# A graph layer's attention probabilities transposed by TensorE instead of by DMA, and the side work placed anew

## The chip, the core and the metric

The kernel runs on one core of a Trainium2 chip. The metric is the device time of one execution in microseconds (us). The engines named below are TensorE (PE, matrix products), ScalarE (ACT), VectorE (DVE), GpSimd (POOL) and SyncE (SP, which here only issues DMAs). Each engine works through its own instruction list in order; between engines, semaphores order the work.

## The reference

128 graphs of 128 nodes with 256 features, float32, go through two residual layers. Both start with a layer norm and a ReLU.

```python
# layer 0: three GRU rounds over the graph
A = (adj != 0)
for i in range(3):
    m = einsum('bnd,de->bne', h, weight[i])
    aggr = einsum('bst,bsd->btd', A, m)
    h = gru_cell(aggr, h, w_ih, w_hh, b_ih, b_hh)   # sigmoid r, z; tanh n
x = x + h
# layer 1: graph attention, one head
h = relu(layernorm(x)); Wh = h @ W.T
s1, s2 = Wh @ a1, Wh @ a2
e = leaky_relu(s1[:, :, None] + s2[:, None, :], 0.2); e = where(adj == 0, -inf, e)
x = x + softmax(e) @ Wh
```

## The kernel before

Four graphs form a group, two groups (a = 0 and a = 1) form a pair, and there are 16 pairs. A GRU state is kept transposed (features on the partitions) in tiles of 128 x 512: two feature chunks (c = 0, 1) of 4 x 128 nodes. Every float32 product is done as three float16 products (high by high, high by low, low by high), so most tiles exist as a `_hi` and a `_lo` part. The high part is written by ACT, the low part by DVE.

The program runs through **slots**. A pair has 6 slots, slot number = 2 * layer + group, and a slot has 8 **steps**, `hn0 r0 in0 z0 hn1 r1 in1 z1`: for each feature chunk the four gate products of the GRU, 6, 12, 6 and 12 matmuls of 512 columns. Each gate has one PSUM bank (`hn_bank`, `r_bank`, `in_bank`, `z_bank`), and PE can only start a gate once ACT or DVE has read the bank's former contents. After the gate of a step comes side work, taken from the table `SIDE[(slot, step)]` of line 59. The same table drives all engines, so an entry such as `("gather", 1, 1, -1)` at (5, 1) puts PE's, ACT's and DVE's part of "gather, group 1, half 1, of the pair before" behind their part of step 1 of slot 5. The last field is a pair offset: the attention of a pair runs during the slots of the next pair, and the layer norm of the next pair (`stats_gnn`, `apply_gnn`, `split_gnn` with offset 1) runs ahead. What remains for the last pair stands in `TAIL`, after all slots. The last pair uses `LAST_SLOT_SIDE` in slot 5, and side work for a pair that does not exist is left out.

The side work that the change touches is the attention of one group:

- `dots`: DVE forms the two dot products of each node (`s12`), four instructions for each half.
- `scores`: PE transposes the second ones into a bank (4 transposes of 128 x 128), DVE adds, applies the leaky ReLU and the mask and takes the row maximum, 6 instructions in a row.
- `softmax`: ACT takes 4 exponentials, each with its row sum.
- `split_probs`: ACT and DVE write the probabilities' high and low float16 parts into `prob_s`; DVE also forms the row factors, 3 small instructions.
- `probs_transpose`: SP starts a DMA transpose of `prob_s` into `pt_s`.
- `gather` (two halves): PE multiplies with the transposed probabilities (12 matmuls of 128 columns), ACT and DVE split the result into `vt_hi`, `vt_lo`. The halves use `s_bank` and `w_bank`.
- `attend` (two halves): PE multiplies with the layer's weights (12 matmuls of 256 columns), DVE scales and adds into `x_out`. The halves use `s_bank` and `w_bank`.

`scores` uses `t_bank`, which it shares with the residual's transposes. `update` is DVE's three instructions for the new state, `split_state` ACT's and DVE's float16 split of it (`ht_s`), `neighbours` the product with the adjacency matrix through `nb_bank`, split by ACT (`nb_hi`) and DVE (`nb_lo`). The layer norm's factors are computed by POOL in ten small instructions between DVE's `stats_gnn` and ACT's `apply_gnn`.

Of the kernel before, what the change touches and what calls it, by code (L numbers as in the profile page):

```python
# [38 lines left out]
P = 128  # L39
# [62 lines left out]
    (1, 6): [("scores", 0, -1)],  # L102
    (3, 6): [("scores", 1, -1)],
    (4, 1): [("softmax", 1, -1)],
# [24 lines left out]
        ("dots", 1, 1), ("split_probs", 0), ("probs_transpose", 0), ("scores", 1), ("gather", 0, 0), ("gather", 0, 1),  # L129
        ("softmax", 1), ("attend", 0, 0), ("split_probs", 1), ("probs_transpose", 1), ("attend", 0, 1), ("store", 0), ("gather", 1, 0),  # L130
# [34 lines left out]
def graph_blocks(nc, x, adj, weight, w_ih, w_hh, b_ih, b_hh, att_w, att_a, out):  # L165
# [5 lines left out]
    with ctx:  # L171
# [441 lines left out]
        prob_s = sb("prob_s", [P, 2, GROUP, P], F16)  # L613
        pt_s = sb("pt_s", [P, 2, GROUP, P], F16)
# [28 lines left out]
        gather_done, s2_done, attend_done = sem("gather_done"), sem("s2_done"), sem("attend_done")  # L643
        pt_landed = [sem(f"pt_landed{a}") for a in range(2)]
# [4 lines left out]
        u_hi_ready, vt_hi_ready, prob_ready, prob_hi_ready = (sem("u_hi_ready"), sem("vt_hi_ready"),  # L649
                                                               sem("prob_ready"), sem("prob_hi_ready"))  # L650
# [4 lines left out]
        u_lo_ready, vt_lo_ready, prob_lo_ready = sem("u_lo_ready"), sem("vt_lo_ready"), sem("prob_lo_ready")  # L655
# [28 lines left out]
        with nc.Block() as block:  # L684
            @block.sync
            def _(sp):
# [35 lines left out]
            def _(pe):  # L722
# [42 lines left out]
                def scores(p, a):  # L765
# [285 lines left out]
```

## Time and profile before

| what | value |
|---|---|
| runs | 1824.46, 1824.98, 1825.68 us; median 1824.98 us |
| profiled execution | its own time 1824.46 us, of which the span of instructions 1822.6 us |
| PE busy | 1779.6 us, 98% of the span |
| DVE busy | 1417.3 us, 78% |
| ACT busy | 1022.5 us, 56% |
| POOL busy | 354.7 us, 19% |
| granted TensorE clock, mean | 0.991 of full speed |
| DMA | 128.87 MB, mean 71 GB/s |
| chain that ended last | PE 96%, DVE 1%, issue 1% |

The span is the time from the first to the last instruction. A PE matmul of 512 columns is shown with a duration of 379 ns, but the next one starts about 215 ns after it: matmuls are pipelined, so what one costs on a full PE is the distance between starts, not its duration. An idle time in brackets is that of the engine just before the instruction, with what ended it.

### The profile page before, as it was taken

How to read it: one execution, taken by the hardware profiler on the slowest of the kernel's cores; microseconds unless marked ns; L12 is line 12 of the kernel's file. 1: busy time of each engine (PE TensorE's matmuls, PEld its weight loads, DVE VectorE, ACT ScalarE, POOL GpSimd, SP SyncE). 2: the span in 40 equal slices, each digit the busy share in tenths (PEclk: the TensorE clock that was granted, in tenths of full speed). 3: DMA queues.
4: the chain of work that ended last, by engine and by line, in shares of the span. 5: the costliest groups of instructions: out<-in, count | busy, mean ns of one | idle time of the engine just before them, and what ended most of it. 6: DMA issues, size and time to landing. Idle time of an engine off the chain costs nothing.

```text
span 1822.6 us, 32181 instructions
## 1 busy us (share of the span) xinstructions
PE 1779.6 (98%) x10492; PEld 945.1 (52%) x10492; DVE 1417.3 (78%) x2801; ACT 1022.5 (56%) x1822; POOL 354.7 (19%) x778
## 2 busy tenths in 40 slices
PE   6999999999999999999999999999999999999993
PEld 5444555545555454555545555454555545555552
DVE  6667788787887877788787887877788787887866
ACT  5556556555555555556555555555556555555552
POOL 1022130311303122130311303122130311303100
PEclk9999999999999999999999999999999999999997
DMA  3322332323323223322323324223322323323221
GB/s 104 76 64 65 70 75 58 90 66 69 87 40 104 57 59 91 69 75 58 89 66 68 87 39 105 57 60 90 69 75 58 88 67 68 88 39 88 41 69 41
DMA packets 325789, 128.87 MB, mean 71 GB/s; under 512 B 241280, under 2 KB 325760, under 8 KB 325760
## 3 DMA queue, kind: packets, MB, share of 16 engines
q1 hardware_dynamic: 325760, 128.50, 30.0%
q8 instruction: 16, 0.26, 0.1%
q14 instruction: 13, 0.11, 0.0%
HBM read 52.96 MB, written 16.78 MB: 38 GB/s over the span
## 4 chain that ended last, share of the span: by engine, by line
PE 96%; DVE 1%; issue 1%; ACT 0%; POOL 0%; DVEq 0%; POOLq 0%; ACTq 0%
PE z_bank L320 27%; PE r_bank L320 27%; PE hn_bank L320 14%; PE in_bank L320 14%; PE s_bank L320 3%; PE w_bank L320 3%; PE nb_bank L334 2%; PE nb_bank L335 2%; PE t_bank L762 2%; PE t_bank L776 1%; ACT relu_att L272 0%; DVE dot_terms L947 0%; PE nb_bank L320 0%; ACT u_hi L858 0%; DVE stats_att L250 0%
## 5 line engine op out<-in xcount | busy, mean ns | idle before, releaser
L837 ACT ACTIVATE n_out<-n_pre,bih 128x512 f32<-128x512 f32 x192 | 138.0, 719 | 238.9 <-DVE n_pre L901 238.6
L320 PE MATMUL hn_bank<-ht_s,wh_hi 128*128 128x512 f16 x768 | 228.4, 379 | 1.7 <-PEq L428 1.7
L846 ACT ACTIVATE ht_s<-ht 128x512 f16<-128x512 f32 x128 | 80.6, 630 | 264.5 <-DVE ht L917 264.5
L320 PE MATMUL r_bank<-ht_s,wh_hi 128*128 128x512 f16 x768 | 228.5, 379 | 0.0
L320 PE MATMUL z_bank<-ht_s,wh_hi 128*128 128x512 f16 x768 | 228.4, 379 | 0.0
L353 DVE TENSOR_TENSOR nb_lo<-nb_bank,nb_hi 128x512 f16<-128x512 f32 x192 | 131.1, 683 | 84.1 <-ACT nb_hi L349 84.0
L896 DVE SCALAR_TENSOR_TENSOR n_pre<-tanh_r,hn_b 128x512 f32<-128x512 f32 x192 | 146.3, 762 | 62.9 <-ACT tanh_r L832 59.0
L297 POOL TENSOR_TENSOR ln_gnn<-stats_gnn 128x4 f32<-128x4 f32 x32 | 18.6, 582 | 893.2 <-DVE stats_gnn L250 893.2
L832 ACT ACTIVATE tanh_r<-r_bank,b_rz,down 128x512 f32<-128x512 f32 x192 | 147.2, 767 | 65.9 <-PE r_bank L320 65.7
L827 ACT ACTIVATE hn_b<-hn_bank,b_hn,down 128x512 f32<-128x512 f32 x192 | 147.9, 770 | 57.0 <-PE hn_bank L320 57.0
L910 DVE SCALAR_TENSOR_TENSOR diff<-ht,n_out 128x512 f32<-128x512 f32 x192 | 132.0, 687 | 38.8 <-ACT n_out L837 38.5
L841 ACT ACTIVATE tanh_z<-z_bank,b_rz,down 128x512 f32<-128x512 f32 x192 | 146.8, 765 | 26.2 <-PE z_bank L320 26.2
L923 DVE SCALAR_TENSOR_TENSOR ht_s<-ht,ht_s 128x512 f16<-128x512 f32 x128 | 88.6, 692 | 89.0 <-ACT ht_s L846 89.0
L914 DVE SCALAR_TENSOR_TENSOR diff<-tanh_z,diff 128x512 f32<-128x512 f32 x192 | 133.6, 696 | 15.7 <-ACT tanh_z L841 9.2
L320 PE MATMUL r_bank<-nb_hi,wi_hi 128*128 128x512 f16 x384 | 145.7, 379 | 0.0
L320 PE MATMUL r_bank<-ht_s,wh_lo 128*128 128x512 f16 x384 | 145.5, 379 | 0.0
L320 PE MATMUL r_bank<-nb_lo,wi_hi 128*128 128x512 f16 x384 | 145.5, 379 | 0.0
L320 PE MATMUL r_bank<-nb_hi,wi_lo 128*128 128x512 f16 x384 | 145.5, 379 | 0.0
L320 PE MATMUL in_bank<-nb_hi,wi_hi 128*128 128x512 f16 x384 | 145.5, 379 | 0.0
L320 PE MATMUL in_bank<-nb_lo,wi_hi 128*128 128x512 f16 x384 | 145.5, 379 | 0.0
L320 PE MATMUL in_bank<-nb_hi,wi_lo 128*128 128x512 f16 x384 | 145.5, 379 | 0.0
L320 PE MATMUL z_bank<-ht_s,wh_lo 128*128 128x512 f16 x384 | 145.5, 379 | 0.0
(190 smaller groups left out, 3939.4 us busy)
## 6 DMA issues: line engine op xcount, KB each, us to landing
x_in<-in_x_dram SPq DMA_DIRECT2D x32, 512.0 KB, 3.8
x_res<-in_x_dram SPq DMA_DIRECT2D x32, 512.0 KB, 4.0
out_dram<-x_out SPq DMA_DIRECT2D x32, 512.0 KB, 5.2
adj_in<-in_adj_dram SPq DMA_DIRECT2D x32, 256.0 KB, 4.0
adj_att<-in_adj_dram SPq DMA_DIRECT2D x32, 256.0 KB, 4.3
h_s<-ht_s SPq DMA_TRANSPOSE x128, 3.0
ht_s<-h_s SPq DMA_TRANSPOSE x64, 3.2
raw_ih<-in_L_gnn_w_ih_dram SPq DMA_DIRECT2D x2, 384.0 KB, 3.7
```

The source lines that it names most:

```text
L320: last = nc.tensor.matmul(bank_ap, w, d, start=start and i == 0, stop=stop and i == len(todo) - 1)
L334: nc.tensor.matmul(block_ap, h_s[a][:, c, 0, b, :], adj_s[a][:, b, :], start=True, stop=False)
L353: nc.vector.tensor_tensor(nb_lo[a][:, c, :], nb_bank[:], nb_hi[a][:, c, :], ALU.subtract).then_inc(nb_lo_ready, 1)
L827: nc.scalar.activation(hn_b[c][:], hn_bank[:], ACT.Identity, bias=b_hn[:, c:c + 1], scale=down_gate).then_inc(hn_ready, 1)
L832: nc.scalar.activation(tanh_r[c][:], r_bank[:], ACT.Tanh, bias=b_rz[:, c:c + 1], scale=down_half).then_inc(tanh_r_ready, 1)
L837: nc.scalar.activation(n_out[c][:], n_pre[c][:], ACT.Tanh, bias=bih[:, 4 + c:5 + c]).then_inc(n_ready, 1)
L841: nc.scalar.activation(tanh_z[c][:], z_bank[:], ACT.Tanh, bias=b_rz[:, 2 + c:3 + c], scale=down_half).then_inc(tanh_z_ready, 1)
L846: nc.scalar.activation(ht_s[layer % 2][a][:, c, 0, :], ht[a][:, c, :], ACT.Copy, scale=HSCALE).then_inc(ht_hi_ready, 1)
L896: nc.vector.scalar_tensor_tensor(n_pre[c][:], tanh_r[c][:], 1.0, hn_b[c][:], ALU.add, ALU.mult).then_inc(rn_ready, 1)
L910: nc.vector.scalar_tensor_tensor(diff[c][:], ht[a][:, c, :], 1.0 / HSCALE if layer == 0 else 1.0, n_out[c][:], ALU.mult, ALU.subtract).the ...
L914: nc.vector.scalar_tensor_tensor(diff[c][:], tanh_z[c][:], 1.0, diff[c][:], ALU.add, ALU.mult).then_inc(zdiff_ready, 1)
L923: nc.vector.scalar_tensor_tensor(ht_s[q][a][:, c, 1, :], ht[a][:, c, :], HSCALE, ht_s[q][a][:, c, 0, :], ALU.mult, ALU.subtract).then_inc( ...
```

## The change

The DMA transpose of the probabilities and the stage `split_probs` are gone. `probs_transpose` is now a stage of PE, ACT and DVE: PE transposes the float32 probabilities into `s_bank` (4 transposes for a group), ACT writes the high part `pt_hi` from that bank and DVE the low part `pt_lo`, after the three small row instructions.

The banks are assigned anew. Inside the slots `scores`, the probabilities' transposes and both halves of `gather` use `s_bank`, both halves of `attend` use `w_bank`. `gather`'s second half so waits until DVE has written `vt_lo` of the first half, and `attend`'s second half until DVE has written `x_out` of the first.

The side table changes for the attention stages: `scores` 0 from (1, 6) to (2, 1), `softmax` 0 from (2, 1) to (2, 3), the probabilities' transposes of group 0 to (2, 6); `dots` of group 1 from (2, 1) and (2, 3) to (3, 2) and (3, 4), `scores` 1 from (3, 6) to (4, 0), `softmax` 1 from (4, 1) to (4, 2), the transposes of group 1 to (4, 5). The places of `gather` and `attend` stay.

```diff
-    (2, 1): [("softmax", 0, -1), ("dots", 1, 0, -1)],
-    (2, 2): [("neighbours", 1, 1, 0, 0), ("split_probs", 0, -1), ("probs_transpose", 0, -1)],
-    (2, 3): [("dots", 1, 1, -1)],
+    (2, 1): [("scores", 0, -1)],
+    (2, 2): [("neighbours", 1, 1, 0, 0)],
+    (2, 3): [("softmax", 0, -1)],
...
+    (2, 6): [("probs_transpose", 0, -1)],
...
         def scores_bank(p, a):
-            return (s_bank, hn_bank)[a] if after_gates(p) else t_bank
+            return hn_bank if after_gates(p) and a == 1 else s_bank
 
         def gather_bank(p, half):
-            return (s_bank, r_bank if after_gates(p) else w_bank)[half]
+            return r_bank if after_gates(p) and half == 1 else s_bank
 
         def attend_bank(p, half):
-            return (z_bank, nb_bank)[half] if after_gates(p) else (s_bank, w_bank)[half]
+            return (z_bank, nb_bank)[half] if after_gates(p) else w_bank
...
-                def probs_transpose(p, a):
-                    sp.wait_ge(prob_lo_ready, per_group(p, a))
...
+                def probs_transpose(p, a):
+                    pe.wait_ge(prob_ready, per_group(p, a))
+                    for b in range(GROUP):
+                        last = nc.tensor.transpose(s_bank[:, b * P:(b + 1) * P], prob[:, b, :], ident[:])
+                    last.then_inc(probs_t_done, 1)
...
                 def gather(p, a, half):
                     n = per_chunk(p, a, half)
                     pe.wait_ge(u_lo_ready, per_group(p, a))
-                    pe.wait_ge(pt_landed[a], per_load(p))
+                    pe.wait_ge(pt_lo_ready, per_group(p, a))
...
-                    elif not after_gates(p):
-                        wait_reached(pe, out_ready, n - 2 + (half == 0))
-                    else:
-                        pe.wait_ge(sum_ready, per_group(p, a))
+                    elif half == 1:
+                        pe.wait_ge(vt_lo_ready, n - 1)
...
-                def split_probs(p, a):
-                    act.wait_ge(prob_ready, per_group(p, a))
...
-                    nc.scalar.activation(prob_s[:, 0], prob[:], ACT.Copy, scale=PSCALE).then_inc(prob_hi_ready, 1)
+                def probs_transpose(p, a):
+                    act.wait_ge(probs_t_done, per_group(p, a))
+                    wait_reached(act, gather_done, per_chunk(p, a, 0) - 1)
+                    nc.scalar.activation(pt_hi[:].rearrange("p b t -> p (b t)"), s_bank[:], ACT.Copy,
+                                         scale=PSCALE).then_inc(pt_hi_ready, 1)
...
-                    dve.wait_ge(prob_hi_ready, n)
-                    nc.vector.scalar_tensor_tensor(prob_s[:, 1], prob[:], PSCALE, prob_s[:, 0], ALU.mult,
-                                                   ALU.subtract).then_inc(prob_lo_ready, 1)
+                    dve.wait_ge(pt_hi_ready, n)
+                    nc.vector.scalar_tensor_tensor(pt_lo[:].rearrange("p b t -> p (b t)"), s_bank[:], PSCALE,
+                                                   pt_hi[:].rearrange("p b t -> p (b t)"), ALU.mult,
+                                                   ALU.subtract).then_inc(pt_lo_ready, 1)
```

First place: DVE at the end of slot 1 and in slot 2. Before, the six instructions of `scores` 0 (from `prob<-adj_att` to `minus_max`) stand at the end of slot 1, ahead of `u_lo`.

```order
L901 SCALAR_TENSOR_TENSOR n_pre<-in_bank,down,n_pre 128x512
L957 TENSOR_SCALAR prob<-adj_att 128x512
L961 TENSOR_TENSOR score<-t_bank,s 128x512
L965 SCALAR_TENSOR_TENSOR score<-score 128x512
L969 TENSOR_TENSOR score<-score,prob 128x512
L971 TENSOR_REDUCE row_max<-score 128x4
L973 TENSOR_SCALAR minus_max<-row_max 128x4
L939 REGISTER_ALU
L941 SCALAR_TENSOR_TENSOR u_lo<-relu_att,u_hi 128x1024
```

In the changed program DVE does them in slot 2, behind `n_pre` of step r0 and ahead of `n_pre` of step in0 and of `nb_lo`.

```order
L882 SCALAR_TENSOR_TENSOR n_pre<-tanh_r,hn_b 128x512
L943 TENSOR_SCALAR prob<-adj_att 128x512
L947 TENSOR_TENSOR score<-s_bank,s 128x512
L951 SCALAR_TENSOR_TENSOR score<-score 128x512
L955 TENSOR_TENSOR score<-score,prob 128x512
L957 TENSOR_REDUCE row_max<-score 128x4
L959 TENSOR_SCALAR minus_max<-row_max 128x4
L887 SCALAR_TENSOR_TENSOR n_pre<-in_bank,down,n_pre 128x512
L350 REGISTER_ALU
L351 TENSOR_TENSOR nb_lo<-nb_bank,nb_hi 128x512
```

The four dot products that stood at this point of slot 2 have moved to slot 3.

Second place: ACT in slot 2, before. The exponentials (`prob,row_sum`) stand behind `tanh_r` of step r0, and the high part `prob_s` behind `nb_hi`.

```order
L846 ACTIVATE ht_s_1<-ht 128x512
L832 ACTIVATE tanh_r<-r_bank,b_rz,down 128x512
L863 ACTIVATE prob,row_sum<-score,minus_max 128x128 x4
L348 REGISTER_ALU
L349 ACTIVATE nb_hi<-nb_bank 128x512
L162 ISA
L873 ACTIVATE prob_s<-prob 128x512
L837 ACTIVATE n_out<-n_pre,bih 128x512
L841 ACTIVATE tanh_z<-z_bank,b_rz,down 128x512
L827 ACTIVATE hn_b<-hn_bank,b_hn,down 128x512
```

The same stretch of ACT in the changed program.

```order
L833 ACTIVATE ht_s_1<-ht 128x512
L819 ACTIVATE tanh_r<-r_bank,b_rz,down 128x512
L346 REGISTER_ALU
L347 ACTIVATE nb_hi<-nb_bank 128x512
L824 ACTIVATE n_out<-n_pre,bih 128x512
L828 ACTIVATE tanh_z<-z_bank,b_rz,down 128x512
L851 ACTIVATE prob,row_sum<-score,minus_max 128x128 x4
L814 ACTIVATE hn_b<-hn_bank,b_hn,down 128x512
```

The exponentials now stand behind `n_out` and `tanh_z` of step z0.

Third place: PE between in1 and z1 of slot 2, in the changed program, where the new transposes stand.

```order
L318 MATMUL in_bank<-nb_lo,wi_hi 128x512
L318 MATMUL in_bank<-nb_hi,wi_lo 128x512
L766 MATMUL s_bank<-ident,prob 128x128 x4
L318 MATMUL z_bank<-ht_s_0,wh_hi 128x512 x2
L318 MATMUL z_bank<-ht_s_0,wh_lo 128x512
```

Before, `z_bank` follows `in_bank` directly at this place.

## Rows read from the trace of the kernel before

**Rows 1.** Windows: length, busy (count) of PE, PEld, DVE, ACT, POOL; clock, DMA, GB/s
```profile
170.00:500.00 330.00, 330.00 (x1958) 174.43 (x1957) 261.96 (x518) 189.25 (x338) 67.39 (x144) 1.00 0.31 72
1770.00:1800.00 30.00, 13.02 (x65) 7.26 (x63) 22.14 (x63) 11.82 (x24) 6.83 (x22) 0.71 0.14 44
```
**Rows 2.** Timeline, PE, slot 1, between in1 and z1: start, us, what [idle before]
```profile
608.17 0.60 PE L776 MATMUL t_bank<-ident,s 128*128 128x128 f32 x4
608.60 0.38 PE L320 MATMUL z_bank<-ht_s,wh_hi 128*128 128x512 f16 x1
```
**Rows 3.** Groups by line, PE: busy us, mean ns of one, idle before
```profile
L776 PE MATMUL t_bank<-ident,s 128*128 128x128 f32 x120 | 18.0, 273 | 0.0
```
**Rows 4.** Timeline, DVE, end of slot 1 and slot 2
```profile
615.19 1.23 DVE L941 SCALAR_TENSOR_TENSOR u_lo<-relu_att,u_hi 128x1024 f16<-128x1024 f32 x1
...
620.50 0.42 DVE L947 CUSTOM_DVE_ANT_0 dot_terms<-relu_att,c 128x256 f32<-128x256 f32 x1
...
621.88 0.75 DVE L901 SCALAR_TENSOR_TENSOR n_pre<-in_bank,down,n_pre 128x512 f32<-128x512 f32 x1
622.54 0.68 DVE L353 TENSOR_TENSOR nb_lo<-nb_bank,nb_hi 128x512 f16<-128x512 f32 x1
```
**Rows 5.** Timeline, ACT, end of slot 1 and slot 2
```profile
613.12 1.04 ACT L858 ACTIVATE u_hi<-relu_att 128x1024 f16<-128x1024 f32 x1
...
619.71 0.39 ACT L863 ACTIVATE prob<-score,minus_max 128x128 f32<-128x128 f32 x1
...
621.25 0.58 ACT L349 ACTIVATE nb_hi<-nb_bank 128x512 f16<-128x512 f32 x1
...
622.66 0.72 ACT L837 ACTIVATE n_out<-n_pre,bih 128x512 f32<-128x512 f32 x1 [0.32 <-DVE n_pre L901]
...
623.95 0.77 ACT L827 ACTIVATE hn_b<-hn_bank,b_hn,down 128x512 f32<-128x512 f32 x1
```
**Rows 6.** Timeline, PE, slot 2: neighbours at step r1, and z1
```profile
623.29 0.22 PE L334 MATMUL nb_bank<-adj_s,h_s 128*128 128x128 f16 x1
...
625.04 0.38 PE L320 MATMUL z_bank<-ht_s,wh_hi 128*128 128x512 f16 x1
```
**Rows 7.** Timeline, DVE, slots 3 to 5: scores of group 1, x_out, statistics, vt_lo
```profile
646.12 0.42 DVE L957 TENSOR_SCALAR prob<-adj_att 128x512 f32<-128x512 int32 x1
...
649.45 0.88 DVE L1001 SCALAR_TENSOR_TENSOR x_out<-w_bank,row_scale,x_res 128x256 f32<-128x256 f32 x2
...
655.75 0.69 DVE L353 TENSOR_TENSOR nb_lo<-nb_bank,nb_hi 128x512 f16<-128x512 f32 x1 [0.48 <-ACT nb_hi L349]
656.36 0.22 DVE L978 TENSOR_SCALAR row_live<-row_max,down 128x4 f32<-128x4 f32 x1
...
657.38 1.40 DVE L250 BATCH_NORM_STATS2 stats_gnn<-x_in 128x6 f32<-128x256 f32 x4
...
671.14 0.69 DVE L990 SCALAR_TENSOR_TENSOR vt_lo<-s_bank,vt_hi 128x512 f16<-128x512 f32 x1 [0.74 <-ACT vt_hi L878]
```
**Rows 8.** Timeline, PE: hn0 of slot 4; both gather halves' places in slot 5
```profile
648.70 0.38 PE L320 MATMUL hn_bank<-ht_s,wh_hi 128*128 128x512 f16 x1
...
670.12 0.28 PE L320 MATMUL w_bank<-pt_s,u_hi 128*128 128x128 f16 x2
...
672.09 0.27 PE L320 MATMUL s_bank<-wa_hi,vt_hi 128*128 128x256 f16 x1
```
**Rows 9.** Timeline, ACT, slot 4: the layer norm of the next pair
```profile
664.02 2.08 ACT L272 ACTIVATE relu_gnn<-x_in,ln_gnn 128x256 f32<-128x256 f32 x4 [2.23 <-POOL ln_gnn L314]
```
**Rows 10.** Timeline, PE, the tail after the last gate
```profile
1782.78 1.09 PE L762 MATMUL t_bank<-ident,ht 128*128 128x128 f32 x4 [3.09 <-DVE x_res L935]
...
1802.32 0.37 PE L320 MATMUL s_bank<-pt_s,u_hi 128*128 128x128 f16 x2 [3.17 <-issue]
...
1812.39 0.27 PE L320 MATMUL s_bank<-pt_s,u_hi 128*128 128x128 f16 x2 [3.94 <-issue]
```

More of the change, by code:

```diff
@@ L73 @@
     (2, 0): [("update", 1, 0, 1, 0), ("split_state", 1, 1, 1, 0), ("transpose", 1, 1, 1, 0)],
-    (2, 1): [("softmax", 0, -1), ("dots", 1, 0, -1)],
-    (2, 2): [("neighbours", 1, 1, 0, 0), ("split_probs", 0, -1), ("probs_transpose", 0, -1)],
-    (2, 3): [("dots", 1, 1, -1)],
+    (2, 1): [("scores", 0, -1)],
+    (2, 2): [("neighbours", 1, 1, 0, 0)],
+    (2, 3): [("softmax", 0, -1)],
     (2, 4): [("update", 0, 1, 0, 0), ("split_state", 0, 2, 0, 0), ("transpose", 0, 2, 0, 0)],
     (2, 5): [("neighbours", 1, 1, 1, 0)],
+    (2, 6): [("probs_transpose", 0, -1)],
     (3, 0): [("update", 0, 1, 1, 0), ("split_state", 0, 2, 1, 0), ("transpose", 0, 2, 1, 0)],
     (3, 1): [("gather", 0, 0, -1)],
-    (3, 2): [("neighbours", 0, 2, 0, 0)],
+    (3, 2): [("neighbours", 0, 2, 0, 0), ("dots", 1, 0, -1)],
     (3, 3): [("gather", 0, 1, -1)],
-    (3, 4): [("update", 1, 1, 0, 0), ("split_state", 1, 2, 0, 0), ("transpose", 1, 2, 0, 0)],
+    (3, 4): [("update", 1, 1, 0, 0), ("split_state", 1, 2, 0, 0), ("transpose", 1, 2, 0, 0), ("dots", 1, 1, -1)],
     (3, 5): [("attend", 0, 0, -1), ("neighbours", 0, 2, 1, 0)],
     (3, 7): [("attend", 0, 1, -1)],
-    (4, 0): [("update", 1, 1, 1, 0), ("split_state", 1, 2, 1, 0), ("transpose", 1, 2, 1, 0),
+    (4, 0): [("update", 1, 1, 1, 0), ("split_state", 1, 2, 1, 0), ("transpose", 1, 2, 1, 0), ("scores", 1, -1),
              ("load_att", 0, 0), ("store", 0, -1)],
-    (4, 2): [("neighbours", 1, 2, 0, 0), ("split_probs", 1, -1), ("probs_transpose", 1, -1)],
+    (4, 2): [("neighbours", 1, 2, 0, 0), ("softmax", 1, -1)],
     (4, 3): [("stats_gnn", 0, 1)],
     (4, 4): [("update", 0, 2, 0, 0)],
-    (4, 5): [("apply_gnn", 0, 1), ("neighbours", 1, 2, 1, 0)],
+    (4, 5): [("probs_transpose", 1, -1), ("apply_gnn", 0, 1), ("neighbours", 1, 2, 1, 0)],
     (4, 6): [("split_gnn", 0, 1), ("first_transpose", 0, 0, 1), ("first_transpose", 0, 1, 1)],
@@ L128 @@
         ("dots", 0, 1), ("scores", 0), ("apply_att", 1), ("split_att", 1), ("softmax", 0), ("dots", 1, 0),
-        ("dots", 1, 1), ("split_probs", 0), ("probs_transpose", 0), ("scores", 1), ("gather", 0, 0), ("gather", 0, 1),
-        ("softmax", 1), ("attend", 0, 0), ("split_probs", 1), ("probs_transpose", 1), ("attend", 0, 1), ("store", 0), ("gather", 1, 0),
+        ("dots", 1, 1), ("probs_transpose", 0), ("scores", 1), ("gather", 0, 0), ("gather", 0, 1),
+        ("softmax", 1), ("attend", 0, 0), ("probs_transpose", 1), ("attend", 0, 1), ("store", 0), ("gather", 1, 0),
         ("gather", 1, 1), ("attend", 1, 0), ("attend", 1, 1), ("store", 1)]
@@ L612, in graph_blocks @@
         prob = sb("prob", [P, GROUP, P], F32)
-        prob_s = sb("prob_s", [P, 2, GROUP, P], F16)
-        pt_s = sb("pt_s", [P, 2, GROUP, P], F16)
+        pt_hi = sb("pt_hi", [P, GROUP, P], F16)
+        pt_lo = sb("pt_lo", [P, GROUP, P], F16)
         row_max = sb("row_max", [P, GROUP], F32)
@@ L642, in graph_blocks @@
         res_t_done = sem("res_t_done")
-        gather_done, s2_done, attend_done = sem("gather_done"), sem("s2_done"), sem("attend_done")
-        pt_landed = [sem(f"pt_landed{a}") for a in range(2)]
+        gather_done, s2_done, probs_t_done, attend_done = (sem("gather_done"), sem("s2_done"), sem("probs_t_done"),
+                                                       sem("attend_done"))
         hn_ready, tanh_r_ready, n_ready, tanh_z_ready = (sem("hn_ready"), sem("tanh_r_ready"), sem("n_ready"),
@@ L806, in attend @@
                         pe.wait_ge(nb_lo_ready, per_gate(p, 1, LAYERS - 1, 1))
-                    elif after_gates(p):
-                        pe.wait_ge(out_ready, n - 2)
+                    else:
+                        wait_reached(pe, out_ready, n - 2 if after_gates(p) else n - 1)
                     for i in range(2):
@@ L817, in _ @@
                     "residual": residual, "neighbours": lambda *which: neighbours_pe(pe, *which), "gather": gather,
-                    "scores": scores, "attend": attend})
+                    "scores": scores, "probs_transpose": probs_transpose, "attend": attend})
             @block.scalar
@@ L861, in softmax @@
                     act.wait_ge(minus_max_ready, per_group(p, a))
+                    wait_reached(act, probs_t_done, per_group(p, a) - 1)
                     for b in range(GROUP):
@@ L1011, in _ @@
                     "neighbours": lambda *which: neighbours_dve(dve, *which), "gather": gather, "scores": scores,
-                    "split_probs": split_probs, "attend": attend})
+                    "probs_transpose": probs_transpose, "attend": attend})
             @block.gpsimd
```

35 lines of the change are left out of this document (8 added, 27 removed).

## The prediction, made before the changed kernel ran

> **What bounds the kernel now.** I read the windows first, then the timelines of PE, DVE and ACT side by side over one pair, then the tail. In the window from 170 to 500 us PE is busy for all of the 330 us at a granted clock of 1.00, while DVE works for 262 and ACT for 189 [rows 1]. So inside the slots every added PE microsecond lengthens the kernel, and a microsecond taken off DVE, ACT or the DMA queue gives back nothing. Only in the tail does PE stand still: in the window from 1770 to 1800 it works for 13 of 30 us, at a clock of 0.71 [rows 1]. The second thing to see is how late the other engines run. The low part `nb_lo` of slot 2 ends at 622.54 + 0.68 = 623.22, and PE starts the next product in the same bank at 623.29 [rows 4, 6]. There is no reserve at that place, although PE shows no idle time.
>
> **The change, part by part.** I name slots by number and give before's times for the pair whose slot 2 starts near 611 us.
>
> *The added transposes.* Four float32 transposes of the same shape stand in PE's timeline from 608.17 to 608.60, so they cost 0.43 us [rows 2]. The transposes of `scores` only move. New are four for each of 32 groups; 30 groups (2 x 15) are done inside slots: 30 x 0.43 = 12.9 us. The two in the tail are counted there. The row of the group shows a mean duration of 273 ns for one transpose [rows 3], four of which would be 1.09 us if nothing overlapped; the starts say otherwise.
> The Trainium skill, page "TensorE: Matmul & The Clock Gate", Part 4 (PE-mode transpose), gives about 275 ns for a 128 x 128 transpose in one kernel's context. The duration in this trace agrees, but as a cost on a full PE the distance between starts decides; with the page's figure as the cost, 128 of them would be 128 x 0.275 = 35 us, an estimate.
>
> *What goes.* The DMA transposes and SP's part go; no PE time inside the slots depends on them, so this is worth nothing there. ACT's `prob_s` copy and DVE's subtraction are replaced by the same two with `s_bank` as source. Both engines have idle time overall, so I count 0; the order is what matters.
>
> *Slot 2, a new wait.* DVE no longer does `scores` 0 before `u_lo`. `u_lo` then only waits for `u_hi`, which ends at 613.12 + 1.04 = 614.16 [rows 5]. It starts at about 614.2 instead of 615.19 [rows 4]: DVE is 0.98 us earlier there. But then `scores` 0 stands where half the dots of group 1 stood. The dots took 621.88 - 620.50 = 1.38 us [rows 4]; the six instructions of `scores` take 649.45 - 646.12 = 3.33 us [rows 7], 1.95 more. `n_pre` of in0 and `nb_lo` behind it come 1.95 - 0.98 = 0.97 us later, so `nb_lo` ends at 624.2. PE arrives at its `neighbours` at the same 623.29 as before, since 0.43 us of transposes left slot 1 and 0.43 came into slot 2. So PE waits about 0.9 us there. Next, ACT: `n_out` starts at 622.66 + 0.97 = 623.63, `n_out` and `tanh_z` take 623.95 - 622.66 = 1.29 us, and only then come the exponentials, which took 621.25 - 619.71 = 1.54 us [rows 5]. They end at about 626.5. PE reaches the new transposes where z1 stood, at 625.04 [rows 6]. From there it must wait for the exponentials, in all 1.46 us (the 0.9 us at `neighbours` are part of it). Queued behind the transposes on PE is z1 and everything after it. I take 0.9 us, not 1.46, because the other new wait (below) gives DVE and ACT back some of their lag before the next slot 2: an estimate, nearer the full value than nothing. Bounds: 0.4 and 1.5. 15 pairs have this place: 13.5 us.
>
> *Slots 4 and 5, a second new wait.* The second half of `gather` 1 at (5, 1) now uses the bank of the first half and waits for its `vt_lo`. PE reaches this place at 670.12 [rows 8]; `vt_lo` of the first half ends at 671.14 + 0.69 = 671.83 [rows 7]. Before, the other bank hid that: PE needed this `vt_lo` only at 672.09 [rows 8], 0.26 us later. In the changed kernel PE comes 0.86 us later (the probabilities' transposes of group 1, and `scores` 1 moved behind hn0 of slot 4). So with everything else unchanged it waits 671.83 - 670.98 = 0.85 us. But the chain to that `vt_lo` starts later as well. It runs from DVE's statistics (657.38) over POOL to ACT's `relu_gnn` (664.02), behind which ACT has `nb_hi`, `n_out`, `tanh_z` and `vt_hi` in its queue [rows 7, 9]. Measured from hn0 of slot 4 (648.70 [rows 8]), the statistics start at +8.68 us. In the changed kernel DVE's `x_out` no longer waits behind `scores`, but only for PE's `attend`, which ends where slot 4 begins: it can start about 0.55 us earlier than its 649.45. The row factors and the old subtraction, 657.38 - 656.36 = 1.02 us, no longer stand before the statistics. Some idle time in that stretch closes up, since DVE is then the late one (0.48 us before `nb_lo` at 655.75, about 0.7 us with what is around it). Against these 2.3 us stand the 3.33 us of `scores` 1, now at (4, 0) [rows 7]: the statistics come 1.0 us later. So PE waits 0.85 + 1.0 = about 1.8 us. Bounds: 0.85 and, if POOL's ten instructions run slower beside a fuller DVE, 2.6. It happens in pairs that have a next pair's layer norm in slot 4 and a former pair's attention: 14 x 1.8 = 25.2 us.
>
> *Other shared banks.* `attend` 1 at (5, 2) and (5, 3) share `w_bank`, but `neighbours`, z0 and residual lie between them, over 3 us of PE work; `gather` 0 and `attend` 0 are two steps apart. I count 0; if DVE were too late there too, it would appear as the upper bounds above.
>
> *The tail.* PE waits 3.17 and 3.94 us for the landed transposes of the last two groups [rows 10], 7.1 together. Both go. In exchange PE does two sets of transposes, which cost about 1.09 us each at the lower clock found there [rows 10]: 7.1 - 2.2 = 4.9, so -5.0 us. Bounds -3 and -7.
>
> *The sum*, against the profiled execution's own 1824.46 us (span 1822.6 and 1.9 around it; it is 0.5 below the median): 12.9 + 13.5 + 25.2 - 5.0 = +46.6, 1871 us. With all bounds low: 12.9 + 6 + 11.9 - 7 = +24, 1848; all high: 12.9 + 22.5 + 36.4 - 3 = +69, 1893.
>
> **The rivals.**
>
> *Only the matmuls.* DVE and ACT make up their lag, PE waits nowhere new: 12.9 - 5.0 = +7.9, 1832 us. For it: DVE idles for 68 of the 330 us in the window [rows 1], and each wait of PE shortens the next. Against it: the 0.85 us at the second gather follows from two times of the trace, without any assumption on order.
>
> *The clock falls.* A wait of PE is followed by a stretch at 1.2 instead of 2.4 GHz. In the tail four transposes after 3.09 us of idling take 1.09 us instead of 0.60 [rows 2, 10]. If the gather and the in0 behind the wait in slot 5 (670.12 to 672.09, 1.97 us [rows 8]) ran at the lower level, they would take 1.97 us more in each of 14 pairs: 14 x 1.97 = 27.6 on top of the forecast, 1899 us. Against it: the waits I expect are below 2 us.
>
> *One after another.* Transposes that do not overlap cost 1.09 instead of 0.43 us: 30 x 0.66 = 19.8 more, 1891 us. Against it: rows 2.
>
> *Not slower: the tail gives it back.* Its place is the last 50 us, where PE idles most. If the loop waits stay away, both waits of 7.1 us vanish with the transposes hidden behind ACT's and DVE's work, and, with fewer pauses, the 13.02 us of work between 1770 and 1800 run at the full clock instead of at 0.71 (0.29 x 13.02 = 3.8) [rows 1], the sum is 12.9 - 7.1 - 3.8 = +2.0, 1826 us. It decides from the point at which the tail saves over 9.3 us and no slot has a wait. Against it: behind the gather in the tail DVE has its own queue.
>
> **How the numbers follow.** Forecast 0.67, of its own range 1849 to 1890; only the matmuls 0.11; the clock falls 0.11; one after another 0.04; not slower 0.05; anything else 0.02. The range for 8 in 10 is 1841 to 1895: it takes in the forecast's bounds and the transposes one after another, and leaves out the two cases below it and most of the clock's. A measurement of this kernel can tell about 0.2% (3.6 us) from no change. Faster by more: 0.02. Within it: 0.06 (the last rival at +2.0, and a little of the unknown rest). Slower: 0.92.
>
> **What would show it.** The transposes `s_bank<-ident,prob`: starts 0.43 us per four, 30 times. In the waits of PE: an entry of `s_bank` transposes (and `nb_bank`) waiting for ACT's `prob` or DVE's `nb_lo` in slot 2, about 0.9 us a pair, and one of `s_bank` waiting for `vt_lo`, about 1.8 us a pair, 14 times; a window like 170 to 500 then shows PE busy for only 97 to 98%. A clock of 1.00 there refutes the clock rival. In the tail the two waits of rows 10 are gone. The forecast is wrong if PE is still busy without a gap inside the slots, or if the waits sit at other banks.

## The result, and the profile after

The changed kernel takes 1865.9 us (median of 4 runs, 1865.6 to 1868.0), the kernel before 1825.3: slower by a ratio of 1.0225, with a 95% interval of 1.0207 to 1.0243. The forecast was 1871. The profiled execution has a span of 1864.6 us against 1822.6.

The windows of the slots come first. Rows of the changed kernel, same columns as [rows 1]:

```profile
170.00:500.00 330.00, 323.15 (x1920) 171.17 (x1917) 254.84 (x507) 183.34 (x326) 62.15 (x137) 1.00 0.28 65
500.00:1000.00 500.00, 491.07 (x2913) 259.21 (x2912) 387.59 (x763) 279.65 (x498) 91.47 (x200) 1.00 0.26 63
```

Where PE had been busy for 330 of 330 us [rows 1], it now works for 323.2: 97.9%, at a granted clock still of 1.00. PE has gaps inside the slots, and the clock does not suffer from them.

Next come the waits of PE: what PE did next and where, what it waited for, us in total, how often, the longest. In the changed kernel:

```profile
PE s_bank L318 <- DVE vt_lo L977: 22.8, 14, 1.8
PE s_bank L766 <- ACT prob L851: 12.1, 16, 5.5
PE hn_bank L759 <- DVE s L933: 1.4, 1, 1.4
PE z_bank L318 <- DVE vt_lo L977: 2.1, 2, 1.4
PE nb_bank L332 <- DVE nb_lo L351: 1.4, 2, 1.2
```

The first row is the second half of `gather` behind the shared bank: 14 times, 1.6 us each. Of the second row one wait of 5.5 us is in the tail; the other 15, 6.6 us in all, are the new transposes in slot 2, waiting for the exponentials. Neither row exists before.

PE's timeline of one pair shows both places and the part that the list of waits does not show:

```profile
637.37 0.38 PE L318 MATMUL r_bank<-nb_hi,wi_lo 128*128 128x512 f16 x1
637.84 0.23 PE L332 MATMUL nb_bank<-adj_s,h_s 128*128 128x128 f16 x1
...
639.38 0.38 PE L318 MATMUL in_bank<-nb_hi,wi_lo 128*128 128x512 f16 x1
640.20 0.66 PE L766 MATMUL s_bank<-ident,prob 128*128 128x128 f32 x4 [0.44 <-ACT prob L851]
640.69 0.59 PE L318 MATMUL z_bank<-ht_s,wh_hi 128*128 128x512 f16 x2
...
685.76 0.38 PE L318 MATMUL r_bank<-nb_hi,wi_lo 128*128 128x512 f16 x1
687.71 0.22 PE L318 MATMUL s_bank<-pt_hi,u_hi 128*128 128x128 f16 x1 [1.57 <-DVE vt_lo L977]
```

A 512-column matmul is followed by the next after 0.215 us. From 637.37 to 637.84 there are 0.47, so 0.25 us are lost at `neighbours`; from 639.38 to 640.20 there are 0.82, 0.61 lost at the transposes; from 685.76 to 687.71 there are 1.95, 1.74 lost at the gather. The bracket shows less each time (0.44, 1.57), because it counts from the modelled end of the last matmul. For a loss on a full PE the distance between starts is the measure.

The tail has become shorter. Rows of the changed kernel that answer to [rows 10]:

```profile
1844.25 1.11 PE L766 MATMUL s_bank<-ident,prob 128*128 128x128 f32 x4 [5.51 <-ACT prob L851]
1846.74 1.12 PE L759 MATMUL hn_bank<-ident,s 128*128 128x128 f32 x4 [1.37 <-DVE s L933]
1852.98 0.60 PE L766 MATMUL s_bank<-ident,prob 128*128 128x128 f32 x4
1855.22 0.22 PE L318 MATMUL s_bank<-pt_hi,u_hi 128*128 128x128 f16 x1 [0.33 <-DVE pt_lo L970]
```

Of the 3.94 us of the second wait 0.33 are left, and the 3.17 us of the first are gone altogether.

To separate the parts, every profiled execution is divided at two instructions: the first matmul into `hn_bank` (start of the slots) and the last matmul into `z_bank` (end of the slots). For the kernel before:

```profile
40.50 0.59 PE L320 MATMUL hn_bank<-ht_s,wh_hi 128*128 128x512 f16 x2 [1.68 <-PEq L428]
...
1778.88 0.38 PE L320 MATMUL z_bank<-nb_hi,wi_lo 128*128 128x512 f16 x1
```

And for the changed kernel:

```profile
40.63 0.59 PE L318 MATMUL hn_bank<-ht_s,wh_hi 128*128 128x512 f16 x2 [1.68 <-PEq L426]
...
1828.05 0.38 PE L318 MATMUL z_bank<-nb_hi,wi_lo 128*128 128x512 f16 x1
```

| kernel | slots start | slots, us | tail, us | median, us |
|---|---|---|---|---|
| before | 40.5 | 1738.4 | 43.7 | 1825.3 |
| changed | 40.6 | 1787.4 | 36.6 | 1865.9 |
| e1 two banks | 41.6 | 1771.8 | 38.3 | 1853.2 |
| e2 scores 0 early | 40.7 | 1774.8 | 36.5 | 1853.8 |
| e3 both of these | 40.6 | 1749.0 | 37.0 | 1830.2 |
| e4 scores 1 early | 40.9 | 1763.6 | 36.5 | 1842.7 |
| e11 scores 0 and 1 early | 42.2 | 1749.3 | 37.0 | 1829.6 |
| e6 before, shared banks | 42.5 | 1757.8 | 44.2 | 1844.8 |
| e7 before, tail on PE | 41.8 | 1738.6 | 37.1 | 1819.7 |
| e8 as e7, dots moved | 40.3 | 1735.7 | 36.7 | 1815.0 |
| e5 all sets doubled | 42.2 | 1798.9 | 39.1 | 1879.0 |
| e9 group 1 doubled | 43.2 | 1787.3 | 36.5 | 1871.5 |
| e10 group 0 doubled | 42.3 | 1795.4 | 38.5 | 1878.0 |

So the change costs 49.0 us inside the slots and gives back 7.2 in the tail: 41.8 of the 42.0 by which the span grew. The start of the slots moves between 40.3 and 43.2 us with no pattern in what was changed, so what stands before it is kept out of the comparisons. The tail moves too, with the granted clock: e1 (38.3 us) and e10 (38.5) run the changed kernel's program there, at a mean clock of 0.69 and 0.68 against its 0.75. A difference of 1 to 2 us in the tail says nothing by itself.

### The profile page after: what moved, and what is told of

Its sections match the earlier page's. It is cut to its first block, busy times and chain, and to the rows that moved or that the text cites. A ratio compares the mean times of both kernels' runs of the same rounds, so it can differ in the third digit from the quotient of the medians.

```text
span 1864.6 us, 32405 instructions
## 1 busy us (share of the span) xinstructions
PE 1797.0 (96%) x10620; PEld 958.6 (51%) x10620; DVE 1420.2 (76%) x2801; ACT 1028.3 (55%) x1822; POOL 346.5 (19%) x778
## 4 chain that ended last, share of the span: by engine, by line
issue 58%; POOL 13%; DVE 9%; PE 8%; ACT 7%; DMA 3%; POOLq 1%; ACTq 0%; DVEq 0%; SPq 0%
DMA ht_s<-h_s 3%; PE z_bank L318 3%; PE r_bank L318 2%; POOL ln_gnn L310 2%; DVE n_pre L887 2%; POOL ln_att L310 2%; ACT relu_gnn L270 2%; DVE dot_terms L933 1%; PE hn_bank L318 1%; ACT tanh_r L819 1%; PE in_bank L318 1%; ACT relu_att L270 1%; DVE stats_att L248 1%; ACT u_hi L845 1%; POOL ln_att L306 1%
## 5 line engine op out<-in xcount | busy, mean ns | idle before, releaser
L295 POOL TENSOR_TENSOR ln_gnn<-stats_gnn 128x4 f32<-128x4 f32 x32 | 12.9, 404 | 901.9 <-DVE stats_gnn L248 901.9
L347 ACT ACTIVATE nb_hi<-nb_bank 128x512 f16<-128x512 f32 x192 | 113.0, 589 | 82.9 <-PE nb_bank L333 82.9
```

The source lines that it names most:

```text
L347: nc.scalar.activation(nb_hi[a][:, c, :], nb_bank[:], ACT.Copy).then_inc(nb_hi_ready, 1)
```

## The experiments

My theory: inside the slots the change costs (a) PE time for 30 sets of transposes, (b) a wait in slot 2, because `scores` and the exponentials of group 0 now stand too late in DVE's and ACT's lists, and (c) a wait in slot 5, because `gather`'s halves share a bank whose reader is at the end of the next pair's layer norm; (b) and (c) are coupled. The rivals: the transposes alone cost the time; the bank alone causes (c), wherever `scores` stands.

**e1, two banks.** The banks of before inside the slots, with the waits that this needs (`scores` waits for the `x_out` of the last attend that used `s_bank`).

```diff
         def gather_bank(p, half):
-            return r_bank if after_gates(p) and half == 1 else s_bank
+            return (s_bank, r_bank if after_gates(p) else w_bank)[half]
         def attend_bank(p, half):
-            return (z_bank, nb_bank)[half] if after_gates(p) else w_bank
+            return (z_bank, nb_bank)[half] if after_gates(p) else (s_bank, w_bank)[half]
```

> The changed kernel with the banks of before inside the slots: gather's and attend's halves use s_bank and w_bank, so the second half of gather no longer waits for vt_lo of the first. Theory (PE waits for a shared bank at the end of a layer-norm chain): the 14 waits of 1.6 to 1.7 us for vt_lo vanish. If the two new waits are coupled (the wait in slot 5 gives DVE and ACT back 0.6 us of their lag before the next slot 2), the wait in slot 2 grows from about 0.85 to about 1.45 us, and the time is 1866 - 24 + 9 = 1851 us; if they only add up, 1842 us. Rival (the transposes on PE and nothing else cost the time): stays at 1866 us.

Measured: 1853.2 us (ratio to before 1.0153, 1.0136 to 1.0170), the slots 15.6 us shorter than in the changed kernel. PE's waits in this kernel:

```profile
PE s_bank L766 <- ACT prob L851: 12.1, 16, 5.5
PE nb_bank L332 <- DVE nb_lo L351: 11.9, 16, 1.2
PE s_bank L759 <- DVE s L933: 5.0, 1, 5.0
```

and slot 2 in its timeline:

```profile
633.50 0.38 PE L318 MATMUL r_bank<-nb_hi,wi_lo 128*128 128x512 f16 x1
634.52 0.23 PE L332 MATMUL nb_bank<-adj_s,h_s 128*128 128x128 f16 x1 [0.65 <-DVE nb_lo L351]
...
636.06 0.38 PE L318 MATMUL in_bank<-nb_hi,wi_lo 128*128 128x512 f16 x1
636.88 0.66 PE L766 MATMUL s_bank<-ident,prob 128*128 128x128 f32 x4 [0.45 <-ACT prob L851]
```

The row of `vt_lo` waits is gone, and a row of 11.9 us for `nb_lo` has come. In starts: 0.81 us are lost at `neighbours` of slot 2 (0.25 in the changed kernel) and 0.60 at the transposes, 1.41 us together where the changed kernel loses 0.86. The coupling is as expected: PE's wait in slot 5 gives DVE and ACT 0.55 us of their lag back, and without it the same 0.55 us return as a wait in the next slot 2. Here the two waits do not add up.

**e2, scores 0 early.** `scores` and `softmax` of group 0 at before's places.

```diff
+    (1, 6): [("scores", 0, -1)],
-    (2, 1): [("scores", 0, -1)],
+    (2, 1): [("softmax", 0, -1)],
-    (2, 3): [("softmax", 0, -1)],
```

> The changed kernel with scores of group 0 back at (1, 6) and its softmax back at (2, 1); all else as changed. Theory: the waits of slot 2 (for nb_lo and for ACT's exponentials, 0.85 us a pair, 15 pairs) vanish, the waits for vt_lo in slot 5 stay or grow a little: 1866 - 13 = 1853 us. Rival (transposes alone): 1866 us.

Measured: 1853.8 us (1.0155, 1.0138 to 1.0172), the slots 12.6 us shorter. The waits of slot 2 are gone (of the row for `prob` only the 5.5 us of the tail remain), and those for `vt_lo` have grown a little:

```profile
PE s_bank L318 <- DVE vt_lo L977: 24.0, 14, 1.9
```

**e3, both.** Two banks and `scores` 0 early.

> Both edits in the changed kernel: two banks for gather and attend, and scores and softmax of group 0 early. Theory: PE has no gap left inside the slots, so the time is that of before plus 30 sets of transposes at 0.43 us (12.9), less the 3 us of small losses of before in slots 2 and 3, less 7 us of tail: 1825 + 12.9 - 3 - 7 = 1828 us. Rival (transposes alone): 1866 us. Rival (other contention remains): something between.

Measured: 1830.2 us (1.0029, 1.0016 to 1.0042). PE has no gap left in the slots:

```profile
170.00:500.00 330.00, 330.00 (x1970) 176.18 (x1969) 260.74 (x516) 188.73 (x336) 66.51 (x144) 1.00 0.28 67
```

The slots are 1749.0 - 1738.4 = 10.6 us longer than before's. That is the price of 30 sets of transposes (12.9 us at 0.43) less small losses of before, 2.3 us by this difference and 2.7 to 2.8 where they are counted below. The rival "transposes alone" falls: of the 49.0 us in the slots 10.6 are left without the two waits, the waits make up the other 38.4, and each of the two is switched off by its own edit.

**e4, scores 1 early.** `scores` of group 1 back at (3, 6) and its `softmax` at (4, 1); the banks stay shared.

```diff
+    (3, 6): [("scores", 1, -1)],
-    (4, 0): [..., ("scores", 1, -1), ...],
+    (4, 1): [("softmax", 1, -1)],
-    (4, 2): [("neighbours", 1, 2, 0, 0), ("softmax", 1, -1)],
+    (4, 2): [("neighbours", 1, 2, 0, 0)],
```

> The changed kernel with scores of group 1 back at (3, 6) and its softmax at (4, 1). Theory: the statistics of the next pair's layer norm come 1.0 us earlier against hn0 of slot 4, so the wait for vt_lo falls from about 1.7 to about 0.8 us in 14 pairs: 1866 - 13 = 1853 us. Rival (the bank alone sets the wait, the order of scores 1 does not matter): 1866 us.

Measured: 1842.7 us (1.0094, 1.0077 to 1.0111), the slots 23.8 us shorter: more than I expected, the whole wait for `vt_lo` is gone although the bank is shared. The layer norm's statistics show why. In the changed kernel, PE's hn0 of slot 4 is at 663.68 and DVE's statistics at:

```profile
673.44 1.39 DVE L248 BATCH_NORM_STATS2 stats_gnn<-x_in 128x6 f32<-128x256 f32 x4
```

In e4 the same two are:

```profile
657.56 0.38 PE L320 MATMUL hn_bank<-ht_s,wh_hi 128*128 128x512 f16 x1
...
665.43 1.39 DVE L250 BATCH_NORM_STATS2 stats_gnn<-x_in 128x6 f32<-128x256 f32 x4
```

So the statistics start +9.76 us after hn0 in the changed kernel, +8.68 before [rows 7, 8] and +7.87 in e4. I had set e4 equal to before, and forgotten that in both new kernels the row factors and the low part of the probabilities no longer stand ahead of the statistics (the 1.02 us of [rows 7]); that these are the 0.81 us is argued, no run moved them alone. What counts is where the chain ends. In e4:

```profile
678.63 0.69 DVE L979 SCALAR_TENSOR_TENSOR vt_lo<-s_bank,vt_hi 128x512 f16<-128x512 f32 x1 [0.74 <-ACT vt_hi L866]
...
679.20 0.38 PE L320 MATMUL r_bank<-nb_hi,wi_lo 128*128 128x512 f16 x1
679.46 0.22 PE L320 MATMUL s_bank<-pt_hi,u_hi 128*128 128x128 f16 x1
```

and in the changed kernel:

```profile
686.87 0.69 DVE L977 SCALAR_TENSOR_TENSOR vt_lo<-s_bank,vt_hi 128x512 f16<-128x512 f32 x1 [0.74 <-ACT vt_hi L864]
```

`vt_lo` ends at 679.32 in e4, 0.10 us before PE is free (679.20 + 0.215), and at 687.56 in the changed kernel, 1.58 us after (685.76 + 0.215). The reserve of e4 is tiny. The rival "the bank alone, wherever `scores` stands" falls: with the shared bank, moving `scores` 1 takes the wait away. The opposite, that the place of `scores` 1 alone makes the wait, falls by e1: there it stands late, the banks are two, and the wait is gone as well. Unlike e1, e4 leaves the losses of slot 2 as they were (0.87 us a pair). So a wait that goes does not always return elsewhere: it returned where the edit left DVE as late as it was, and did not where the edit made DVE earlier.

**e6, shared banks alone.** The kernel before, with only the bank assignment of `gather` and `attend` and its waits taken from the change.

```diff
         def gather_bank(p, half):
-            return (s_bank, r_bank if after_gates(p) else w_bank)[half]
+            return r_bank if after_gates(p) and half == 1 else s_bank
         def attend_bank(p, half):
-            return (z_bank, nb_bank)[half] if after_gates(p) else (s_bank, w_bank)[half]
+            return (z_bank, nb_bank)[half] if after_gates(p) else w_bank
```

> The kernel before (DMA transposes, its own side table, scores in t_bank) with one part of the change alone: both halves of gather in s_bank, both halves of attend in w_bank, with the changed kernel's waits. Theory: PE arrives at gather's second half at 670.12 and vt_lo of the first ends at 671.83, so a wait of 1.6 to 1.7 us in 14 pairs; about 0.2 us of it come back where PE then runs later in slots 2 and 3 (the small losses of before): 1825 + 24 - 3 = 1846 us. Rival (the wait comes from moving scores 1, not from the bank): 1825 us.

Measured: 1844.8 us (1.0106, 1.0090 to 1.0121), the slots 19.4 us longer.

```profile
679.55 0.27 PE L320 MATMUL s_bank<-pt_s,u_hi 128*128 128x128 f16 x2 [1.41 <-DVE vt_lo L990]
```

In starts the loss is about 1.57 us, 14 times (22.3 us in all), less 2.8 us of before's small losses in slot 3, which are gone here. With before's table the shared bank alone costs 19 us although `scores` 1 stands early, with the table of e4 nothing: the place of `scores` 1 is not the whole answer either. Counted from hn0 of slot 4, PE is free for the gather at +21.42 and `vt_lo` ends at +22.85 in e6, in most pairs; in e4 it is +21.86 and +21.77. Of the 1.5 us between the two, 0.44 are PE's later arrival, 0.66 the earlier statistics, and 0.42 the shorter way from the statistics' end to `relu_gnn` (5.10 against 4.68 us, see the last section). What decides is whether `vt_lo` is late, and in before the second bank hid that by 0.26 us.

**e11, both scores early.** The changed kernel with the edits of e2 and e4, banks shared.

> The changed kernel with scores and softmax of both groups at the places of before, banks as changed (shared). Theory (a shared bank costs only where its reader is late; with scores 1 early the reader is on time, as in the run with scores 1 alone early): both waits vanish, 1866 - 12.7 - 24 = 1829 us, the same as with two banks and scores 0 early (1830). Rival (scores 0 and 1 early bring back the lag of slots 2 and 3, so a wait for vt_lo or nb_lo returns): 1835 us or more.

Measured: 1829.6 us (1.0024, 1.0014 to 1.0034), the slots 1749.3 us, as in e3. Two different repairs end at the same bound, PE's own work.

**e5, e9, e10, transposes twice.** Each set of four transposes issued a second time, same result: all sets (e5), those of group 1 inside the slots (e9), those of group 0 inside the slots (e10).

```diff
-                    for b in range(GROUP):
-                        last = nc.tensor.transpose(s_bank[:, b * P:(b + 1) * P], prob[:, b, :], ident[:])
+                    for again in range(2):
+                        for b in range(GROUP):
+                            last = nc.tensor.transpose(s_bank[:, b * P:(b + 1) * P], prob[:, b, :], ident[:])
```

> The changed kernel with each set of four probabilities' transposes issued twice (same result). Theory: in slot 2 the set stands behind PE's wait for the exponentials, so each extra set costs its 0.43 us, 15 times = 6.5 us; in slot 4 it stands ahead of the wait for vt_lo and is swallowed by it (14 of 15 times); the tail gains about 1 us: 1866 + 7.5 = 1873 us. Rival (PE is full, each extra set costs 0.43 us): 1866 + 14 = 1880 us. Rival (transposes cost their full 0.27 us each): 1866 + 34 = 1900 us.

Measured: 1879.0 us (1.0290, 1.0275 to 1.0306). I had expected that slot 5's wait swallows the extra sets of group 1; the time is that of the rival. So I ran the groups apart.

> The changed kernel with the probabilities' transposes of group 1 issued twice inside the slots (15 extra sets, same result). PE reaches the vt_lo wait of slot 5 0.44 us later in 14 pairs. Theory A (the wait swallows it): 1866 us, the waits for vt_lo fall from 22.8 to 17 us. Theory B (the chain from the statistics to vt_lo gets later too, since POOL's instructions fall beside other DVE instructions: 5.2 instead of 4.9 us from statistics to relu_gnn in the run with all sets doubled): the waits fall to 20 to 21 us and the time is 1866 + 4 = 1870 us. Theory C (nothing is swallowed): 1866 + 6.6 = 1872.5 us.

Measured: 1871.5 us (1.0253, 1.0239 to 1.0267), but the slots take 1787.3 us, the same as in the changed kernel with its 1787.4. The waits of e9:

```profile
PE s_bank L318 <- DVE vt_lo L978: 15.8, 14, 1.1
```

They are 7.0 us shorter than the changed kernel's: in most pairs the loss in starts falls by the set's own 0.44 us, from 1.73 to 1.29. In the slots theory A holds: the wait swallows the extra work entirely. Of the median's 5.6 us the profiled execution (1868.8) shows 2.6 before the slots start, where nothing was changed (43.2 against 40.6; 1.5 of it is PE's wait for the load into `raw_w`, 2.0 against 0.5 us), and none in the slots; for the other executions this stays open.

> The changed kernel with the probabilities' transposes of group 0 issued twice inside the slots (15 extra sets). They stand behind PE's wait for the exponentials in slot 2, so all theories but a hidden transpose say 15 x 0.43 = 6.5 us: 1872.5 us. If the extra time lets DVE and ACT catch up before slot 4, less: 1866 to 1870 us.

Measured: 1878.0 us (1.0285, 1.0271 to 1.0299). The slots are 8.0 us longer than in the changed kernel: 6.5 for 15 sets (a pair takes 113.10 us against 112.67) and about 1.5 in some pairs, of which 0.8 are longer waits for `vt_lo` (23.6 us in all against 22.8) and 0.6 losses at `neighbours` of slot 2, counted in starts. The tail is 1.9 us longer, at a granted clock of 0.68 against 0.75, and the start 1.6 us, of which 1.4 are the wait for `raw_w`; neither holds an instruction that was changed. For e5 the slots give +11.5: 8.0 for group 0, and about 3.5 for group 1, of which e9 had shown none. What differs is POOL's share of the chain (see the last section): from the statistics' end to `relu_gnn` e5 takes 5.2 to 5.3 us, e9 and most pairs of the changed kernel 4.9. So in these traces small extra work was swallowed or not along with how POOL's instructions fell beside DVE's; that this is the cause is argued, no run set it by itself.

**e7, only the tail on PE.** The kernel before, DMA transposes in the slots, and the last pair's probabilities transposed on PE; from `s_bank` ACT and DVE write both parts into the same `pt_s`. PE's part of the edit:

```diff
+                def probs_transpose(p, a):
+                    if not after_gates(p):
+                        return
+                    pe.wait_ge(prob_ready, per_group(p, a))
+                    for b in range(GROUP):
+                        last = nc.tensor.transpose(s_bank[:, b * P:(b + 1) * P], prob[:, b, :], ident[:])
+                    last.then_inc(probs_t_done, 1)
```

> The kernel before in all slots, and only the last pair's probabilities (in the tail) transposed on PE as in the changed kernel. Theory: the tail was 46.1 us from the first matmul of the last z gate in before and 38.9 in the changed kernel, so 1825 - 7 = 1818 us. Rival (the tail's gain came from a clock that more PE work before it had kept up): 1823 to 1825 us.

Measured: 1819.7 us (0.9969, 0.9957 to 0.9981). The slots are unchanged (1738.6), the tail is 37.1 instead of 43.7. The tail's gain belongs to the transposes there; it does not need the changed slots ahead of it.

**e8, dots moved too.** As e7, and the dots of group 1 at (3, 2) and (3, 4), as in the changed kernel.

```diff
-    (2, 1): [("softmax", 0, -1), ("dots", 1, 0, -1)],
+    (2, 1): [("softmax", 0, -1)],
-    (2, 3): [("dots", 1, 1, -1)],
-    (3, 2): [("neighbours", 0, 2, 0, 0)],
+    (3, 2): [("neighbours", 0, 2, 0, 0), ("dots", 1, 0, -1)],
-    (3, 4): [("update", 1, 1, 0, 0), ("split_state", 1, 2, 0, 0), ("transpose", 1, 2, 0, 0)],
+    (3, 4): [("update", 1, 1, 0, 0), ("split_state", 1, 2, 0, 0), ("transpose", 1, 2, 0, 0), ("dots", 1, 1, -1)],
```

> As e7_tail_on_pe, and the dots of group 1 moved from slot 2 to (3, 2) and (3, 4), where the changed kernel has them. Theory: DVE is 1.4 to 2.8 us less late in slot 2, the losses of PE at the start of slot 3 (0.13 us and about 0.1 us a pair, 15 pairs) vanish: 1818 - 3 = 1815 us. Rival: they come from something else, 1818 us, or slot 3 becomes late instead, above 1818 us.

Measured: 1815.0 us (0.9947, 0.9933 to 0.9960), the slots 2.7 us shorter than before's, and the fastest version of all. Two parts of the change were good: PE transposes where PE is idle (e7), and, on top of that, the dots out of slot 2. Against before it is faster by 0.5%, most of it in the tail.

## Why the prediction held, and where it was off

- *What bounds the kernel.* PE without a gap, and DVE late in slot 2 with no reserve: confirmed by e3, e8 and e11, whose slots follow PE's own work, and by e2, which removes only lateness and gains 12.6 us.
- *The added transposes.* Forecast 0.43 us a set. In slot 2, behind the wait, a set takes 0.49 (640.20 to 640.69), in slot 4 it takes 0.44; e3's slots give 10.6 us for all, with before's small losses taken off. Both sets of a pair together cost 0.93 us and not 0.86. The transposes overlap, as the starts said; the rival "one after another" would have needed 32.7.
- *Slot 2.* Forecast 1.46 us without the coupling, and 0.9 as the value taken. Measured 1.41 without it (e1) and 0.86 with it. The 1.46 was worked out; the 0.9 was picked between 0.4 and 1.5, and that it hit is partly luck. The 0.9 us that I gave for the wait at `neighbours` before any give-back is 0.81 in e1.
- *Slots 4 and 5.* Forecast 1.8 us, 14 times. Measured 1.73 to 1.74 in most pairs, 25.1 us for all 14. The step to it, statistics 1.0 us later against hn0 of slot 4, measured 1.08. Two small errors cancel behind it. The way from the statistics' end to `relu_gnn` is 4.91 us in most pairs instead of 5.23, and the forecast had kept it: `vt_lo` ends only 0.75 us later against hn0, and 1.58 us after PE is free. And PE starts 0.15 us after `vt_lo` ends (687.71 against 687.56), which the forecast left out.
- *Small losses of before, which the sum did not contain.* In slot 3 of before PE loses 0.14 us between hn0 and r0 and 0.09 us inside r0, ahead of the first product with `nb_hi`, without any idle time shown:

```profile
628.71 0.38 PE L320 MATMUL hn_bank<-ht_s,wh_lo 128*128 128x512 f16 x1
629.06 0.60 PE L320 MATMUL r_bank<-ht_s,wh_hi 128*128 128x512 f16 x2
...
630.15 0.38 PE L320 MATMUL r_bank<-ht_s,wh_lo 128*128 128x512 f16 x1
630.45 0.39 PE L320 MATMUL r_bank<-nb_hi,wi_hi 128*128 128x512 f16 x1
```

  It happens in 12 pairs, 2.8 us in all; it is gone in the changed kernel, and e8 gains 2.7 us by moving the dots. The forecast's 51.6 us for the slots (12.9 + 13.5 + 25.2) against the measured 49.0 then come apart as 13.9 (the sets, 15 x 0.93) + 12.9 (slot 2, 15 x 0.86) + 25.1 (the gather) less 2.8, or 49.1: these small losses are most of the difference.
- *The tail: the term that was mis-sized.* Forecast -5.0, measured -7.2 (43.7 to 36.6), -6.6 in e7. I charged PE's two sets at 1.09 us each. The first set does take 1.11 us, but PE still waits 1.37 us for DVE's dots right behind it: it lies in idle time and costs nothing (5.51 + 1.11 + 1.37 us stand where before's kernel has one wait of 8.00). The second takes 0.44 us (1852.98 to 1853.42). From the last `z_bank` matmul to the gather of the last group the tail is 6.3 us shorter (27.2 against 33.5), behind it 0.9. The clock probably helped: the mean granted clock in the tail is 0.77 against 0.70 in before (windows of 38.9 and 46.1 us). Here are those windows, first of the changed kernel:

```profile
1825.70:1864.60 38.90, 17.06 (x133) 12.70 (x131) 28.24 (x77) 11.93 (x30) 4.12 (x11) 0.77 0.11 39
```

then of the kernel before:

```profile
1776.50:1822.60 46.10, 18.32 (x125) 13.32 (x123) 28.59 (x77) 11.91 (x30) 4.12 (x11) 0.70 0.16 45
```

- *The clock rival.* It falls: over the 29 waits inside the slots the granted clock is 1.00 in both windows shown above. The longest of them is 1.8 us; the tail, where the clock does fall, has waits of 3 to 8 us in the two kernels. Even there a wait is not always followed by the lower level: behind the same 3.09 us the four residual transposes took 1.09 us in before [rows 10] and 0.63 us in the changed kernel.
- *What the coupling was called.* I had called the step from 1.46 to 0.9 an estimate "nearer the full value than nothing"; e1 makes it a measured 0.55 us. The coupling is no constant: in e4 the wait of slot 5 went and the losses of slot 2 did not grow.

## What to carry to other kernels

On a full engine look for places with no reserve, where a buffer is freed just as it is needed: no wait shows there, and an edit that delays its reader or takes the second buffer away costs the whole delay in every iteration. Work out the arrival of both sides from one iteration's timelines, in the changed order, and remember that a wait can give the other engines time back, so that repairs need not add up. The same operation can be wrong in the steady part, where its engine is full (30 sets of transposes: 12.9 us by their starts, +10.6 net of the other small gains), and right in the tail, where that engine idles (-6.6 us); so choose it for each stage.

## What the runs showed of the hardware

Most of POOL's small instructions (128 x 4 elements) take 0.20 us, and about 0.64 when they start inside certain DVE instructions. In the changed kernel POOL's layer norm factors run beside DVE's `update`. POOL:

```profile
675.17 0.65 POOL L296 TENSOR_TENSOR ln_gnn<-stats_gnn 128x4 f32<-128x4 f32 x1
675.78 0.20 POOL L297 TENSOR_TENSOR ln_gnn<-stats_gnn 128x4 f32<-128x4 f32 x1
675.93 0.64 POOL L299 TENSOR_TENSOR ln_gnn<-ln_gnn,consts 128x4 f32<-128x4 f32 x1
676.53 0.19 POOL L300 TENSOR_TENSOR ln_gnn<-ln_gnn 128x4 f32<-128x4 f32 x1
676.68 0.64 POOL L302 TENSOR_TENSOR ln_gnn<-ln_gnn,consts 128x4 f32<-128x4 f32 x1
```

and DVE in the same kernel at the same time:

```profile
675.07 0.68 DVE L896 SCALAR_TENSOR_TENSOR diff<-ht,n_out 128x512 f32<-128x512 f32 x1
675.79 0.72 DVE L900 SCALAR_TENSOR_TENSOR diff<-tanh_z,diff 128x512 f32<-128x512 f32 x1
676.55 0.71 DVE L903 SCALAR_TENSOR_TENSOR ht<-diff,n_out 128x512 f32<-128x512 f32 x1
```

A POOL instruction that starts inside one of these DVE instructions ends about when that one ends (675.82 beside 675.75, 676.57 beside 676.51, 677.32 beside 677.26). The factors are eleven such instructions in the trace (not ten, as said above), one of which takes 1.01 us here, and the way from the statistics' end to `relu_gnn`, where ACT waits for POOL, takes anything from 4.45 to 5.3 us inside the slots. The Trainium skill, page "SBUF — State Buffer", section "Who interferes with whom", states that a DVE instruction with two SBUF inputs contends with a GpSimd instruction that reads SBUF, and calls the port pair they share an exclusive lock. The trace agrees, by the ends above; no run here changed it by itself.

The other thing I had not expected is how much of a difference of a few us can come from outside the part that was changed: between two kernels whose slots take the same time to 0.1 us (the changed one and e9) the medians are 5.6 us apart, and in the profiled executions 2.6 us of it stand before the first slot, 1.5 of them in one wait of PE for a DMA load.
